# Token stage: the turned rows' copies ahead of the exponentials on ACT, their stores behind

### What does this kernel compute?

```python
xs = x.reshape(b, c, n).transpose(0, 2, 1)        # b = 2, c = 192, n = 128*128
xn = _ln(xs, g1, b1)
q = xn @ wq_w + wq_b                              # 10 numbers a token
k = td @ wk_w + wk_b
v = td @ wv_w + wv_b
qn = q / jnp.maximum(jnp.linalg.norm(q, axis=-1, keepdims=True), 1e-12)
kn = k / jnp.maximum(jnp.linalg.norm(k, axis=-1, keepdims=True), 1e-12)
sim = jnp.einsum('bnr,mr->bnm', qn, kn)
sim = jax.nn.softmax(sim * scale, axis=-1)        # over the 128 entries
x_atd = jnp.einsum('bnm,mc->bnc', sim, v)
tk_id = jnp.argmax(sim, axis=-1)                  # the token's category
sort_idx = jnp.argsort(tk_id, axis=-1)            # tokens sorted by category
...                                               # attention in groups, a 5x5 convolution, layer 1
```

### What does the change do?

In ACT's period, the two copies of the next block's turned rows, with their waits, stand ahead of the exponentials of this block instead of behind them. The two stores of `xT`, which were issued right behind the copies, stay behind the exponentials.

```diff
@@ -537,6 +537,13 @@
                         act.wait_ge(s_xh, j + 1)
                         act.dma_start(xh_v[bass.ds(j, 1)].rearrange("a p t c -> (a p) t c"),
                                       xh[:, :, :]).then_inc(o_xh, 16)
+                    if front:
+                        act.wait_ge(s_xb, j + 1)
+                        act.wait_ge(o_xT, j * 32 + 32)
+                        for k in range(2):
+                            ins = nc.scalar.activation(xT[:, k, :].rearrange("p (t r x) -> p t r x", t=NX, r=TT),
+                                                       pX[:, k, :].rearrange("p (r t x) -> p t r x", t=NX, r=TT), ACT.Copy)
+                        ins.then_inc(s_xc, 1)
                     if mid:
                         act.wait_ge(s_m, i + 1)
                         for t in range(TT):
@@ -544,12 +551,6 @@
                                                        scale=qn[:, t:t + 1], accum_out=esum[:, t:t + 1])
                         ins.then_inc(s_e, 1)
                     if front:
-                        act.wait_ge(s_xb, j + 1)
-                        act.wait_ge(o_xT, j * 32 + 32)
-                        for k in range(2):
-                            ins = nc.scalar.activation(xT[:, k, :].rearrange("p (t r x) -> p t r x", t=NX, r=TT),
-                                                       pX[:, k, :].rearrange("p (r t x) -> p t r x", t=NX, r=TT), ACT.Copy)
-                        ins.then_inc(s_xc, 1)
                         act.wait_ge(s_xc, j + 2)
                         for k in range(2):
                             act.dma_start(xt_v[bass.ds(j // NB, 1), bass.ds((j % NB) // 2, 1), bass.ds(j % 2, 1), k]
```

### What did one profiled run look like?

How to read it: one execution, slowest core, us unless ns; L and a number is a source line. 1 busy time by engine, 2 the same in 40 slices (tenths; PEclk the granted TensorE clock), 3 DMA queues, 4 the chain that set the end, 5 groups by cost and what they waited for, 6 DMA issues and landing times. The chain is left out here.

```text
span 6849.1 us, 104610 instructions
## 1 busy us (share of the span) xinstructions
PE 5791.8 (85%) x35919; PEld 4210.9 (61%) x35982; DVE 3484.1 (51%) x8322; ACT 2568.6 (38%) x5597; POOL 1703.9 (25%) x1916
## 2 busy tenths in 40 slices
PE   6777776899999999988888888898788985998947
PEld 4444444577777777766767767677777874455412
DVE  5777776655555555542222223222245444877732
ACT  3444443355555555542423324231000001577423
POOL 0005643952000000011011110110222224395631
PEclk8777777899999999999999999997799997999978
DMA  3333562255434441047777877875587775676767
GB/s 98 95 98 87 136 174 75 96 162 168 116 112 112 116 117 35 28 126 219 223 239 227 255 216 219 257 222 169 143 220 205 202 206 209 181 221 163 223 202 238
DMA packets 980110, 1131.44 MB, mean 165 GB/s; under 512 B 245666, under 2 KB 822633, under 8 KB 957547
## 3 DMA queue, kind: packets, MB, share of 16 engines
q1 hardware_dynamic: 722144, 872.29, 42.9%
q0 software_dynamic: 68224, 180.44, 8.9%
q10 hardware_dynamic: 189450, 74.79, 4.9%
HBM read 708.14 MB, written 479.33 MB: 173 GB/s over the span
## 5 line engine op out<-in xcount | busy, mean ns | idle before, releaser
L1712 DVE TENSOR_TENSOR f_g<-f_g,f_h 128x2048 f32<-128x2048 f32 x98 | 224.7, 2293 | 862.6 <-ACT f_g L1655 862.6
L1910 PE MATMUL j_p<-j_w,j_s 128*128 128x192 f32 x3072 | 563.5, 335 | 94.9 <-DMA j_std<-summed_pixels 94.9
L1425 POOL DMA_DIRECT2D f_side<-f_h x392 | 231.2, 597 | 1558.3 <-ACT f_h L1647 758.3
L1910 PEld LDWEIGHTS j_p<-j_w,j_s 128*128 128x128 f32 x3072 | 521.0, 196 | 120.1 <-DMA j_std<-summed_pixels 92.3
L1268 DVE TENSOR_REDUCE a_mxs<-a_pS 128x4 f32<-128x1024 f32 x256 | 313.5, 1225 | 521.3 <-PE a_pS L1107 521.3
L1604 PE MATMUL f_pB<-f_h,f_TB 32*128 32x240 f32 x1568 | 461.7, 417 | 121.8 <-issue 51.2
L1202 ACT ACTIVATE a_eT<-a_pT 128x512 f32<-128x512 f32 x512 | 305.4, 596 | 675.0 <-PE a_pT L1116 675.0
L2482 DVE SCALAR_TENSOR_TENSOR w_pC<-w_u,w_wp,w_pC 128x289 f32<-128x289 f32 (+4 forms) x976 | 467.8, 555 | 82.1 <-PE w_pC L2380 79.8
L1655 ACT ACTIVATE f_g<-f_pB 128x2048 f32<-128x2048 f32 x98 | 184.0, 1877 | 848.4 <-DMA summed_pixels<-f_g 497.4
L1194 ACT ACTIVATE a_e<-a_pS,a_nmx 128x256 f32<-128x256 f32 x1024 | 474.9, 475 | 53.7 <-DVE a_nmx L1269 53.5
L2380 PE MATMUL w_pC<-w_u,w_diag 128*128 128x306 f32 (+4 forms) x1376 | 487.4, 493 | 7.9 <-DVE w_acc L2492 7.9
(11 more groups left out here) (303 smaller groups left out, 12467.8 us busy)
## 6 DMA issues: line engine op xcount, KB each, us to landing
summed_pixels<-f_g SPq DMA_DIRECT2D x98, 1024.0 KB, 12.1
j_s<-summed_pixels SPq DMA_DIRECT2D x128, 768.0 KB
tile_weights<-taps_flat SPq DMA_DIRECT2D x128, 392.0 KB, 4.9
f_xn<-xhat_tiles SPq DMA_DIRECT2D x98, 512.0 KB, 3.8
f_TA<-tile_weights SPq DMA_DIRECT2D x98, 512.0 KB, 10.1
f_TB<-ring_weights SPq DMA_DIRECT2D x98, 512.0 KB, 11.8
f_g<-xhat_tiles SPq DMA_DIRECT2D x96, 512.0 KB, 3.7
ring_weights<-taps_flat SPq DMA_DIRECT2D x112, 392.0 KB, 4.8
```

The lines of the kernel that those rows point to most:

```text
L1910: nc.tensor.matmul(dst, s[:, n % 2, px, c, b * P:(b + 1) * P], w2[:, c, :], start=(c == 0), stop=False)
```

### What were the times without the change?

| What | us |
|---|---|
| Time, median of 3 runs (6834.17 to 6851.87) | 6849.94 |
| Profiled execution: its own time | 6851.36 |
| Its span in the trace | 6849.1 |
| Of the stretch from 60 to 1110 us (inside the token stage), 1050 us: PE busy | 768.49 |
| DVE busy | 790.19 |
| ACT busy | 477.09 |
| GpSimd busy | 311.06 |

### What was expected?

DVE was taken to bound the block once its lookup wait is used up; of 75 us freeable, 0.75 us a block over 62 blocks, about 47 us, gave 6803 us, range 6775 to 6840.

### Did it help?

Change in run time: -1.1%.

The changed kernel takes 6763.88 us (median of 4 runs, 6759.95 to 6779.49); the kernel before took 6843.19 us beside it (6834.17 to 6851.87). The ratio is 0.9888, 95% interval 0.9866 to 0.9911: 79 us faster, where 47 us were forecast and the range ended at 6775 us.

The account below looks back on a forecast made before the run.

Parts of the forecast that it names:

- The mechanism: Token stage: PE idles for exponentials it does not need; 1.2 us of each copy wait can go, 75 us in all.
- The step that failed: Token stage: not all 75 us shortens the loop; counted 0.75 us a block over 62 blocks, about 47 us.
- one period: Token-stage period shown in the profile: PE's idle time was only 1.66 us, which frees 0.5 us.
- the cut: DVE's lookup wait, 97.7 us in 61 times, gets used up, then DVE bounds the block: 75 us becomes about 47.
- The tail on ACT: Behind the copies: table load 1.28, exponentials about 1.8, stores' issue about 0.9, 4.0 us beside PE's 3.9; just fits.
- The other side: Where ACT's tail does not fit, query copies start late, ACT bounds: 6887 us; slower by over 0.3% given 0.07.

### Why was the prediction wrong, though much of its mechanism was right?

- The mechanism. The forecast was that PE idles between turning the next block's rows and the lookup only because ACT does four exponentials first, and that 1.2 us of the 2.42 us a block can go, 75 us in all. That happened: PE's wait for the copies fell from 149.8 to 77.4 us over the same 62 waits, to 1.25 us each. That the token stage became 75.1 us shorter in the profiled executions, just what was freed, is chance, since a part of it came another way (below); the timed runs gave 79 us (ratio 0.9888).
- The step that failed. The forecast cut the 75 us to 47, 0.75 us a block, because DVE bounds the block once its own wait for the lookup is used up, and because one period showed only 0.5 us to be won. It had no term for PE's clock: it set PE's lookup and queries at 3.9 us, their time at the higher clock. The stage gave 1.21 us a block. With PE's waits filled in both orders by matmuls that nothing reads, so that nearly every lookup ran at the higher clock, the order was worth 57.2 us by the start of DVE's last instruction of the stage, 0.92 us a block. So the 0.75 was too little by some 10 us, and the clock, put at nothing, brought about 18 us more; the timed runs, less exact, put its part at 19 to 30 us.
- What of the cut was right. DVE did become the bound where the clock was held: its wait for the lookup went from 65.8 to 5.0 us, and plain blocks (from 60 to 510 us, away from the turns of DVE's loop) from 14.65 to 13.7 us. Without the fill DVE's wait fell from 97.7 to 30.0 us, and PE now waits for DVE's probabilities (101.1 us, 26.8 before). The period that showed 0.5 us was one at the higher clock, whose PE wait of 1.66 us was well under the mean of 2.42; such blocks became 0.7 to 1.0 us shorter. Why that is more than the 0.5 us of PE's wait is not shown.
- The main cause of the gain is the order itself: the copies no longer stand behind the exponentials. With PE's waits filled, so that its clock mattered little, the old order took 6783.0 us and the new one 6734.3: 48.7 us, good to some 20 us, and about 12 more that GpSimd's scatter hid at the end of the stage there. Plain blocks became 0.95 us shorter; every eighth block, in which DVE's loop turns and the maxima come about 3 us late, went from 17.6 to 18.8 us to 16.0 to 16.5. There the copies no longer wait with the exponentials for the maxima: that wait, 37.4 us in 14 times before, is not in the changed kernel's list. Its timeline shows late maxima: the copies start at 424.07, with the maxima only ready at about 424.4 and the exponentials at 426.46.

```profile
423.57 0.69 DVE L633 TENSOR_REDUCE t_smax<-t_pS 128x4 f32<-128x512 f32 x1 [3.01 <-issue]
...
424.07 1.08 ACT L544 ACTIVATE t_xT<-t_pX 96x512 f32<-96x512 f32 x2 [3.96 <-PE t_pX L393]
424.29 0.16 DVE L634 SCALAR_TENSOR_TENSOR t_nmx<-t_smax,t_qn 128x4 f32<-128x4 f32 x1
...
426.46 0.46 ACT L550 ACTIVATE t_e<-t_pS,t_nmx,t_qn 128x128 f32<-128x128 f32 x1
```

- PE's clock. From 60 to 510 us PE ran the lookup wholly or in part at its lower clock in 19 of 28 blocks before and in 7 of 30 after, while the granted clock of the stretch rose only from 0.75 to 0.78. That a lower clock costs this loop dear is shown by filling PE's waits in the old order alone: it raised the granted clock of this stretch from 0.75 to 0.89 and took 68 us off. Of the change's 79 us, the part that is left over the order's worth at a nearly held clock is 79 less 49 to 60, 19 to 30 us. Each ratio is known to about 0.2%, 14 us, so the times alone do not prove this part; the traces bear it out (75.1 us against 57.2, and the count of lookups). The two parts do not simply add: blocks with the lookup at the lower clock, most of them only in part before and wholly after, took 16.3 to 16.9 us before (away from the turns of DVE's loop) and 17.1 after, so in these no gain is seen. Why the changed order gave more blocks the higher clock was not tested.
- The Trainium skill, in "TensorE: Matmul & The Clock Gate", section "What's actually happening", has it that the gate passes half or all of the clock pulses depending on how busy PE has been recently. This case agrees: the same matmul took 592 or 1169 ns, and filling PE's waits raised the granted clock from 0.75 to 0.89.
- The tail on ACT. The forecast put table load, exponentials and the stores' issue behind the copies, 4.0 us, "just fits". It took less: in a block at the higher clock the copies end at 375.88 and the exponentials at 379.06, 3.2 us, and the query copies start at 379.74, 0.68 us after ACT was free. The issue of the stores, 0.9 us in the forecast's sum, costs nothing, since it runs while the exponentials do. That is not a detail: with the stores put directly behind the copies, ACT idled 1.50 us a block for them, and the kernel took 6817.7 us, 33 us faster than before instead of 79. So the stores' place behind the exponentials is worth about 46 us, more than half of the change.
- The Trainium skill, in "ScalarE: Activation LUTs", section "What ACT_TABLE_LOAD costs", gives about 1283 ns for a table load and about 1380 ns more for a drain. The trace agrees with the mean of 1283 ns, but shows no drain: in the block above the load starts 0.01 us after the copies and the first exponential 0.02 us after the load. The change moves the load and the exponentials behind the copies, into time in which ACT had waited for the queries (324.7 us over the stage before, 73.0 after).
- The other side. Slower was forecast, 6887 us, for the case that ACT's tail does not fit and delays the query copies. In the changed kernel the query copies were not delayed in the block above. With the stores directly behind the copies they were, and DVE waited 73.2 us for the exponentials, but the kernel was still 33 us faster than before.
- Where GpSimd works out the places of the first image's tokens (165 us before and after), blocks went from about 20.3 to 19.3 us only: nine blocks of 183 us became nine of 174.

### What carries over to other kernels?

When a wait is to be freed, do not take its worth from one period: here one period showed 0.5 us, the order was worth 0.92 us a block with the clock nearly held, and 1.21 us as the kernel ran. Ask whose wait is used up next, and sort the blocks by TensorE's clock before taking a mean. In ACT's order put first what another engine needs, then long work that nobody waits for soon, and behind it the DMA issues that depend on the first: here they went out while the long work ran, where directly behind their producer they stopped ACT until the producer had signalled. In a loop of short bursts on TensorE look at the granted clock of the stretch, and at which matmuls run at which clock, since a wait removed can pay a second time there.

### What was not expected of the hardware?

- A DMA issue that stands behind four exponentials in ACT's program was issued in the midst of them (377.81 and 378.30 in the changed kernel, with the exponentials running from 377.19 to 379.06). The same issue directly behind the copies that it waits for kept ACT idle for 1.50 us.
- Matmuls that nothing reads, 10 a block in the old order, made the kernel 68 us faster (ratio 0.9898), with the granted clock of 60 to 510 us up from 0.75 to 0.89; PE's two longest waits a block before were on average only 1.4 and 2.4 us.
- In the changed kernel the lookup at 390.91 us ran at the lower clock (3.73 us instead of 1.96), though in the 65 us before it PE, with its weight loads, had never stood idle for more than 1.5 us at a time (read from the timeline).
- DVE waited 3.0 us and more at the turns of its loop (3.01 at 423.57, "issue"), and this wait names no releaser. The Trainium skill, in "Runtime: NRT & Kernel Launch", section "Instruction fetch mechanics", holds that a taken branch out of the fetched pages stalls until its target is fetched. The trace agrees in that the wait comes at the loop's turn, in every eighth block from 60 to 510 us, but no run here shows the fetch itself.
